# Scatters of normed rows two to a sequence, with three rooms for the rows, in a fused attention and mixture-of-experts kernel

### Which function is being tuned?

```python
x = x + cross_attention(layernorm(x), ctx, ctx)      # 16 heads of 16
h = layernorm(x)
probs = softmax(h @ router)                          # 8 experts
weights, indices = top_k(probs, 2)
norm_weights = softmax(weights)
x = x + sum over the two experts e of norm_weights[e] * ((silu(h @ gate[e]) * (h @ up[e])) @ down[e])
```

### What was edited?

`xn2` gets three rooms, taken by the group's number modulo three. The second norm waits for the scatters of the group three earlier. GpSimd's order in a group changes. Before it was four scatters, two scatters, `root2(g - 1)`, two scatters, `keep_x(g + 1)`, `root(g + 2)`. Afterwards two scatters stand at each of the four sequences: those of b 0 and 1 ahead of `root2`, those of b 2 behind `keep_x`, those of b 3 behind `root(g + 2)`. The early table uses the first half of the context buffer in place of two tiles of its own, and its steps 1 to 3 run at the end of group 14, step 4 and step 5 in the first two sequences of group 15.

```diff
-        xn2 = sb("xn2", [P, 2, GROUP, ROW])
+        xn2 = sb("xn2", [P, ROOMS, GROUP, ROW])                       # ROOMS = 3
...
-        early_rooms = (sb("early_past", [P, EARLY * EXPERTS]), sb("early_tiles", [P, EXPERTS * (TOKENS // P)]))
+        spare_ctx = ctxT_sb[:, 0].rearrange("p c t -> p (c t)")
+        early_rooms = (spare_ctx[:, 0:EARLY * EXPERTS], spare_ctx[:, 512:1024])
...
             def stage_a(g, u, core, prev, prev2, prev3, nxt, far):     # GpSimd
                 for b in range(GROUP):
                     if b == 3 and far:
                         root(g + 2)
-                    if b == 0 and prev3:
-                        write_rows(g - 3, 1 - u, 0)
+                    if prev3 and b < 2:
+                        write_rows(g - 3, 0, (2 * b, 2 * b + 2))
                     if b == 1:
-                        if prev3:
-                            write_rows(g - 3, 1 - u, 1, (0, 2))
                         if prev:
                             root2(g - 1)
-                        if prev3:
-                            write_rows(g - 3, 1 - u, 1, (2, GROUP))
                         if nxt:
                             keep_x(g + 1, 1 - u)
+                    if prev3 and b >= 2:
+                        write_rows(g - 3, 1, (2 * b - 4, 2 * b - 2))
...
-            def second_norm(g, u, pieces):
+            def second_norm(g, pieces):
                 wait(act, s_shift2, g + 1)
-                if not isinstance(g, int) or g > 1:
-                    wait(act, s_scat, BLANKS * 16 + (g - 1) * 2 * GROUP * 16)
-                normalise(xn2[:, u], x1, rstd2, shift2, pieces, s_norm2, cut=True)
+                if g >= ROOMS:
+                    wait(act, s_scat, BLANKS * 16 + (g - ROOMS + 1) * 2 * GROUP * 16)
+                normalise(xn2[:, g % ROOMS], x1, rstd2, shift2, pieces, s_norm2, cut=True)
...
-                    if b == 0 and g == EARLY_GROUPS + 2:
+                    if b == 3 and g == EARLY_GROUPS + 2:
+                        dve.wait_ge(s_v, g * GROUP + GROUP)
                         early_table(1)
-                    if b == 1 and g == EARLY_GROUPS + 2:
                         early_table(2)
-                    if b == 3 and g == EARLY_GROUPS + 2:
                         early_table(3)
+                    if b == 0 and g == EARLY_GROUPS + 3:
                         early_table(4)
-                    if b == 0 and g == EARLY_GROUPS + 3:
+                    if b == 1 and g == EARLY_GROUPS + 3:
                         early_table(5)
```

More of the change, by code:

```diff
@@ L39 @@
 STRIPS = 4
+ROOMS = 3
 EARLY_GROUPS = GROUPS - 4
@@ L151, in moe_attention @@
         edges = sb("edges", [P, TOKENS // P])
-        early_rooms = (sb("early_past", [P, EARLY * EXPERTS]), sb("early_tiles", [P, EXPERTS * (TOKENS // P)]))
-        late_rooms = (ctxT_sb[:, 0].rearrange("p c t -> p (c t)"), x_bo[:, 0].rearrange("p s d -> p (s d)"))
+        spare_ctx = ctxT_sb[:, 0].rearrange("p c t -> p (c t)")
+        early_rooms = (spare_ctx[:, 0:EARLY * EXPERTS], spare_ctx[:, 512:1024])
+        late_rooms = (spare_ctx, x_bo[:, 0].rearrange("p s d -> p (s d)"))
         expert_f, skipped, row_f = (sb(n, [P, TABLE]) for n in ("expert_f", "skipped", "row_f"))
@@ L384, in _ @@
             nc.gpsimd.iota(blank[:, TOKEN:ROW], pattern=[[0, 1]], base=TOKENS, channel_multiplier=1, **small).then_inc(s_const, 1)
-            nc.gpsimd.iota(xn2[:, :, :, TOKEN], pattern=[[GROUP * TOK, 2], [TOK, GROUP]], base=-2 * GROUP * TOK,
+            nc.gpsimd.iota(xn2[:, :, :, TOKEN], pattern=[[GROUP * TOK, ROOMS], [TOK, GROUP]], base=-ROOMS * GROUP * TOK,
                            channel_multiplier=1, **small).then_inc(s_const, 1)
@@ L404, in keep_x, with write_rows @@
                                         ALU.add).then_inc(s_xbo, 1)
-            def write_rows(g, u, half, part=(0, GROUP)):
+            def write_rows(g, half, part=(0, GROUP)):
                 wait(pool, s_route, g * ROUTE_STEPS + ROUTE_STEPS)
@@ L411, in write_rows @@
                         out=sorted_x[:, :], out_offset=bass.IndirectOffsetOnAxis(ap=slots_now[:, i:i + 1], axis=0),
-                        in_=xn2[:, u, i % GROUP, :], in_offset=None).then_inc(s_scat, 16)
+                        in_=xn2[:, g % ROOMS, i % GROUP, :], in_offset=None).then_inc(s_scat, 16)
             def stage_a(g, u, core, prev, prev2, prev3, nxt, far):
@@ L462, in behind_tile @@
                 if t in (0, 1):
-                    write_rows(GROUPS - 3, 1, t)
+                    write_rows(GROUPS - 3, t)
                 if t == 3:
@@ L466, in behind_tile @@
                 if t in (10, 11):
-                    write_rows(GROUPS - 2, 0, t - 10)
+                    write_rows(GROUPS - 2, t - 10)
                 if t in (16, 17):
-                    write_rows(GROUPS - 1, 1, t - 16)
+                    write_rows(GROUPS - 1, t - 16)
                 if t in (18, 19):
@@ L554, in project, with x1_swapped @@
                 product(bank[:, 0:D], [(attnT[:, c * P:(c + 1) * P], wo_sb[:, c, :]) for c in range(DC)]).then_inc(s_proj, 1)
-            def x1_swapped(g, u, c, bank):
+            def x1_swapped(g, c, bank):
                 if c == 0:
@@ L560, in x1_swapped @@
                 for b in range(GROUP):
-                    last = nc.tensor.transpose(bank[:, b * P:(b + 1) * P], xn2[:, u, b, c * P:(c + 1) * P], ident[:])
+                    last = nc.tensor.transpose(bank[:, b * P:(b + 1) * P], xn2[:, g % ROOMS, b, c * P:(c + 1) * P], ident[:])
                 last.then_inc(s_n2T, 1)
@@ L648, in stage_a @@
                         wait(pe, s_less, i * 2 + 2)
-                        x1_swapped(g - 1, 1 - u, b - 2, other_bank(i, 3))
+                        x1_swapped(g - 1, b - 2, other_bank(i, 3))
                     if b == 0 and prev2:
@@ L722, in behind_tile @@
                     wait(pe, s_x1, SEQS)
-                    x1_swapped(GROUPS - 1, 1, 0, work[:, 1, :])
+                    x1_swapped(GROUPS - 1, 0, work[:, 1, :])
                     places(GROUPS - 2, att)
                 if t == 9:
-                    x1_swapped(GROUPS - 1, 1, 1, work[:, 1, :])
+                    x1_swapped(GROUPS - 1, 1, work[:, 1, :])
                 if t == 10:
@@ L861, in stage_a @@
                     if b == 2 and prev:
-                        second_norm(g - 1, 1 - u, (0, 1, 2, 3))
+                        second_norm(g - 1, (0, 1, 2, 3))
                     if i == SEQS - 1:
@@ L910, in behind_tile @@
                 if t == 7:
-                    second_norm(GROUPS - 1, 1, (0, 1, 2, 3))
+                    second_norm(GROUPS - 1, (0, 1, 2, 3))
                 if t == 8:
@@ L1022, in route_shift, with route_first @@
                 assert steps.n == SHIFTED
-            def route_first(g, u):
+            def route_first(g):
                 steps = Steps(dve, s_route, g * ROUTE_STEPS, SHIFTED)
@@ L1028, in route_first, with route_second @@
                 steps.then(nc.vector.scalar_tensor_tensor(tied[:], logits[:], 0.0, over_group(first_rank), ALU.is_equal, ALU.mult))
-                steps.then(nc.vector.reduce_max(xn2[:, u, :, RANKS], tied[:], AX.X))
-                steps.then(nc.vector.tensor_tensor(picks[:, 0], tied[:], over_experts(xn2[:, u, :, RANKS]), ALU.is_equal))
-            def route_second(g, u):
+                steps.then(nc.vector.reduce_max(xn2[:, g % ROOMS, :, RANKS], tied[:], AX.X))
+                steps.then(nc.vector.tensor_tensor(picks[:, 0], tied[:], over_experts(xn2[:, g % ROOMS, :, RANKS]), ALU.is_equal))
+            def route_second(g):
                 steps = Steps(dve, s_route, g * ROUTE_STEPS, SHIFTED + 3)
@@ L1038, in route_second, with route_third @@
                 steps.then(nc.vector.reciprocal(share[:], total[:]))
-            def route_third(g, u):
+            def route_third(g):
                 steps = Steps(dve, s_route, g * ROUTE_STEPS, SHIFTED + 7)
@@ L1043, in route_third, with route_fourth @@
                 steps.then(nc.vector.tensor_tensor(tied[:], tied[:], over_group(first_rank), ALU.mult))
-                steps.then(nc.vector.reduce_max(xn2[:, u, :, RANKS + 1], tied[:], AX.X))
-                steps.then(nc.vector.tensor_tensor(picks[:, 1], tied[:], over_experts(xn2[:, u, :, RANKS + 1]), ALU.is_equal))
-            def route_fourth(g, u):
+                steps.then(nc.vector.reduce_max(xn2[:, g % ROOMS, :, RANKS + 1], tied[:], AX.X))
+                steps.then(nc.vector.tensor_tensor(picks[:, 1], tied[:], over_experts(xn2[:, g % ROOMS, :, RANKS + 1]), ALU.is_equal))
+            def route_fourth(g):
                 steps = Steps(dve, s_route, g * ROUTE_STEPS, SHIFTED + 11)
@@ L1064, in route_read_places, with route_rows @@
                 assert steps.n == PLACES_READ, steps.n
-            def route_rows(g, u):
+            def route_rows(g):
                 steps = Steps(dve, s_route, g * ROUTE_STEPS, PLACES_READ)
                 wait(dve, s_gexp, g + 1)
```

(44 more changed lines are left out.)

### Where does the old version spend its time?

One profiled execution on the slowest core, in us unless ns is written; L12 is line 12 of the kernel. 1 busy time (PEld: TensorE's weight loads), 2 busy tenths in 40 slices (PEclk: granted clock), 3 DMA queues, 4 the chain that ended last, 5 costly groups with the idle time before them and its releaser, 6 DMA issues.

```text
span 1301.5 us, 37901 instructions
## 1 busy us (share of the span) xinstructions
PE 1242.8 (95%) x13134; PEld 1058.1 (81%) x13135; DVE 689.8 (53%) x2038; ACT 699.3 (54%) x1106; POOL 424.9 (33%) x353
## 2 busy tenths in 40 slices
PE   6999999999999999889999999999999999999996
PEld 3666666666666666679999999999999999999996
DVE  2667777777777778854454333333333333333332
ACT  2666666666666665456654444445444445544443
POOL 2211333333333333224554322322222332222232
PEclk8999999999999999999999999999999999999999
DMA  4433444444444433224444343333333333333332
GB/s 118 136 115 117 146 145 135 144 146 146 147 146 147 121 109 97 87 40 83 79 91 75 50 54 50 50 50 52 49 49 49 51 50 50 51 50 49 49 51 35
DMA packets 177100, 112.53 MB, mean 86 GB/s; under 512 B 108864, under 2 KB 164160, under 8 KB 176992
## 3 DMA queue, kind: packets, MB, share of 16 engines
q1 hardware_dynamic: 149504, 72.91, 22.9%
q0 software_dynamic: 26400, 37.09, 16.2%
q10 hardware_dynamic: 1088, 1.05, 0.2%
HBM read 48.72 MB, written 45.46 MB: 72 GB/s over the span
## 4 chain that ended last, share of the span: by engine, by line
PE 87%; DVE 5%; issue 2%; ACT 2%; DMA 2%; SPq 0%; POOL 0%; ACTq 0%; DVEq 0%; POOLq 0%
PE banks L491 72%; PE banks L545 5%; PE banks L520 4%; PE banks L534 4%; ACT v_aug L824 1%; PE banks L497 1%; DMA out<-x_sb,token 1%; PE banks L561 1%; DVE att_rows L994 1%; PE banks L569 1%; DMA heads<-qT 1%; DVE row_max L981 1%; DVE q_less L988 1%; DVE stats L956 1%; DMA ctxT_sb<-in_ctx 1%
## 5 line engine op out<-in xcount | busy, mean ns | idle before, releaser
L444 POOL DMA_INDIRECT out<-x_sb,token x135 | 210.2, 1557 | 466.2 <-DVE x_sb L1269 358.1
L1258 DVE TENSOR_TENSOR qT<-qT,banks 128x512 f32<-128x512 f32 x135 | 93.0, 689 | 347.4 <-PE banks L491 346.8
L835 ACT ACTIVATE qT<-banks 128x512 f32<-128x512 f32 x135 | 80.6, 597 | 332.5 <-PE banks L491 327.3
L491 PEld LDWEIGHTS banks<-xnT,kT 128*128 128x128 f32 x2176 | 253.3, 192 | 3.8 <-issue 0.4
L491 PE MATMUL banks<-down_sb,qT 128*128 x1080 | 255.6, 380 | 0.8 <-DVE x_sb L1269 0.8
L491 PE MATMUL banks<-xnT,kT 128*128 128x128 f32 x2176 | 254.2, 275 | 0.0
L491 PEld LDWEIGHTS banks<-xnT,probs 128*128 128x128 f32 x2144 | 249.5, 192 | 4.4 <-DVE xnT L1253 0.9
L491 PE MATMUL banks<-xnT,probs 128*128 128x128 f32 x2144 | 250.7, 275 | 0.5 <-DVE xnT L1253 0.5
L491 PEld LDWEIGHTS banks<-down_sb,qT 128*128 128x128 f32 x1080 | 195.0, 191 | 21.9 <-issue 1.2
L981 DVE TENSOR_REDUCE row_max<-banks 128x16 f32<-128x2048 f32 x64 | 146.7, 2292 | 91.0 <-PE banks L520 78.2
L410 POOL DMA_INDIRECT sorted_x<-xn,slots_now x128 | 125.4, 980 | 137.9 <-DVE slots_now L1080 77.0
(11 more groups left out here) (156 smaller groups left out, 1526.6 us busy)
## 6 DMA issues: line engine op xcount, KB each, us to landing
xn<-sorted_x SPq DMA_DIRECT2D x544, 32.0 KB
x_sb<-in_x SPq DMA_DIRECT2D x16, 512.0 KB, 3.9
ctxT_sb<-in_ctx SPq DMA_DIRECT2D x16, 512.0 KB, 4.1
heads<-kT SPq DMA_DIRECT2D x128, 64.0 KB
heads<-qT SPq DMA_DIRECT2D x128, 64.0 KB, 2.3
out<-x SPq DMA_DIRECT2D x16, 512.0 KB, 3.4
gate_sb<-_L_ffn_kernel_gating_EDF SPq DMA_DIRECT2D x8, 512.0 KB, 4.7
up_sb<-in_L_ffn_kernel_up_EDF SPq DMA_DIRECT2D x8, 512.0 KB, 4.7
```

Of the source, the lines that this page charges most:

```text
L444: pool.indirect_dma_start(out=out[:, :], out_offset=bass.IndirectOffsetOnAxis(ap=token[:, v, :], axis=0), in_=ys[:, u, :], in_offset=None, ...
L491: last = nc.tensor.matmul(dst, lhsT, rhs, start=(i == 0), stop=(i == len(pairs) - 1))
L835: nc.scalar.activation(gatedT[:, u, :], score[:, u, :], ACT.Silu).then_inc(s_silu, 1)
L1258: nc.vector.tensor_tensor(fusedT[:, u, :], gatedT[:, u, :], score[:, 2 + u, :], ALU.mult).then_inc(s_fuse, 1)
```

### What were the times without the change?

| | before |
|---|---|
| time, median of 3 runs | 1304.42 us (1303.08 to 1304.93) |
| profiled execution, its own time | 1303.22 us |
| its span | 1301.5 us |
| TensorE (PE) busy | 1242.8 us, 95% |
| VectorE (DVE) busy | 689.8 us, 53% |
| ScalarE (ACT) busy | 699.3 us, 54% |
| GpSimd (POOL) busy | 424.9 us, 33% |
| PE, VectorE, ScalarE and GpSimd in 300.00 to 334.70 us, about one group of the first stage | 33.14, 26.00, 21.49 and 12.96 us |
| granted clock in that stretch | 1.00 |

### Faster or slower?

The edit cost 0.95% of the run time.

| | before | after |
|---|---|---|
| median | 1302.99 us (8 runs, 1301.0 to 1304.93) | 1315.39 us (7 runs, 1313.17 to 1317.54) |
| ratio, with its 95% interval | 1 | 1.0095 [1.0083, 1.0107] |
| span of the profiled execution | 1301.5 us | 1314.4 us |

A forecast was written before the change was run, and what follows sets the result against it. TensorE sets the first stage's pace, with short latency chains through VectorE. 1304.4 - 1 + 9 + 1 gave near 1313 us, told as 1311 since a fast landing was as likely as not; range 1301.5 to 1321.

The forecast's parts named there:

- The chain: Groups 4 to 14: last two scatters behind root land late, delaying VectorE's cast and q_less; TensorE's transposes held 0.8 us each.
- The rule of the step: First-stage transposes: q_less ending 1.4 us later holds TensorE 0.8 us; a 2 us landing gives 0.3, 3.5 us gives 1.8.
- The size of the wait: Before the slots' write: landing 2.5 us after issue, eleven times, 9 us; 3 us if landing takes 2, 20 if 3.5.
- The early table: End of group 14: the table's steps put about 1 us more in VectorE's way.
- What it took away: ScalarE's second norm: its two waits for scatters, 1.7 us in all, vanish; 1 us counted saved, part being hidden.
- The way to the other side: End of a group: two scatters land within 1.7 us, nobody waits, head loads get more room, 1302 us; faster had chance 0.16.

### Why was the prediction right in its direction and mechanism, and wrong in four sizes?

**The main cause.** The changed kernel takes 1315.39 us in place of 1302.99. The change issues the last two scatters of a group at the end of that group, right behind `root(g + 2)`. VectorE may write the slots of the next group, in one tile, only when they have landed, and that write stands in its order ahead of the subtraction (`q_less`) that TensorE's transposes need. So nine times, in groups 4 to 12, VectorE waits 1.0 to 3.6 us for a DMA, 17.8 us in all, and TensorE with it. With a second room for the slots and every scatter left in its new place the kernel takes 1302.44 us in place of 1315.39: 12.9 us of the measured loss of 12.4 (the rest of the change nets out near zero). With still one tile for the slots, but the old order of the scatters and the last two right behind `keep_x`, 15.0 us or more ahead of the write, it takes 1302.66 us.

**The chain.** The prediction had said that in the group it read, group 9, two scatters behind `root` are issued by 328.7 us, that the write of the slots (a cast), the subtraction and the transposes come in that order, and that the transposes have 0.6 us of slack. All of that holds: the last scatter's issue ends at 328.54, and in that group a wait of 1.49 us makes the interval from the first sequence to the second 0.7 us longer. The rule of the step, wait less 0.6, gives 0.9.

**The size of the wait.** The prediction took 2.5 us from the end of the issue to the landing, eleven times the same, and so 9 us. Measured are 2.3 to 2.7 us in five groups and 3.7 to 5.3 in four; in groups 13 and 14 the cast comes 2.0 and 2.7 us after the issue by itself and does not wait. It then took 2 us off its own sum of 1313, because a landing of 2 us was as likely as not; none of the nine was as fast. What was not seen is the load of 512 KB of weights, issued at 327.3 us between the two scatters. With those loads put in other sequences the landing takes 1.6 to 2.3 us in seven groups of nine, the waits fall from 17.8 to 8.2 us in all and the kernel takes 1303.65 us. In groups 11 and 12 it still takes 3.2 and 3.1 us without the load; why is open. The Trainium skill ("DMA: Bandwidth & Descriptors", "Anatomy of one DMA — SWDGE (gpsimd) path") gives about 2.0 us as the fixed cost of one DMA issued by GpSimd, most of it the confirmation of the last write. Counted from the end of the issue, the trace without the load agrees with it roughly in those seven groups. The trace with the load does not in four, where it is 3.7 to 5.3 us: group by group the landing takes 0.3 to 2.2 us longer with the load than without.

**The clock.** The prediction priced a wait by the time that TensorE is held. In groups 11 and 12 TensorE idled for 2.0 and 2.9 us at full clock and then ran at the lower level, 1.2 GHz, for part of the next matmuls (granted 0.81 and 0.76 in the two stretches of 4 us at the end of group 11's wait and behind it, 0.76 and 0.82 for group 12's). The two intervals from the first sequence to the second grew by 3.8 and 4.8 us for waits of 3.0 and 3.6. All nine grew by 14.9 us in the trace; by the medians of the runs the wait is worth 12.9 us. The prediction had 9.

**The early table.** The prediction put the new places of the table's steps at 1 us, with no row behind it. This part of the change alone costs 4.5 us (1307.55 against 1303.05 us). What the term left out is who waits behind VectorE: the fourth sequence of group 14 is followed at once by a row maximum on which TensorE waits, and the table's steps ahead of it now take 3.5 us in place of 2.0. TensorE idles 1.88 us there and 0.36 before. Step 5 stands ahead of such a row maximum too, two sequences later, where TensorE idles 2.7 us; from the second to the fourth sequence of group 15 it takes 18.9 us in place of 17.1. The clock falls in this group in both kernels, for longer in the changed one (granted 0.50 in 546 to 550 us and in 566 to 570 us; in the kernel before 0.58 in 538 to 542 us and 0.63 in 554 to 558 us).

**What it took away.** The prediction had 1 us for the second norm's waits for scatters, which the third room removes. With GpSimd's old order and the new table, the kernel with three rooms takes 1305.54 us and with two 1307.55, 2.0 us more. The traces of the two show 1.3 us of it at the two places of the waits, so the term was too small by 0.3 to 1.0 us.

**What was missed.** With fewer scatters ahead of it `keep_x`, GpSimd's addition of x and the bias, begins earlier: 0.08 us after VectorE's row maximum of the third sequence in group 10 (378.07 against 377.99 us), and 0.40 us after it in group 11 of the kernel before (411.39 against 410.99), where it stands behind a scatter. That shortens a routing step on VectorE that comes right behind that row maximum. Its group of instructions in 60 to 540 us of the kernel before, with the total us and the mean of one in ns behind the bar:

```profile
L1042 DVE TENSOR_TENSOR tied<-rest,second 128x32 f32<-128x32 f32 x13 | 7.0, 540 | 0.0
```

And this is the changed one:

```profile
L1042 DVE TENSOR_TENSOR tied<-rest,second 128x32 f32<-128x32 f32 x13 | 3.6, 281 | 0.0
```

The timeline of the kernel before shows what runs beside it.

```profile
410.41 0.97 POOL L410 DMA_INDIRECT sorted_x<-xn,slots_now  x1 [0.30 <-issue]
...
410.99 2.29 DVE L981 TENSOR_REDUCE row_max<-banks 128x16 f32<-128x2048 f32 x1 [0.84 <-DVE share L1038]
...
411.39 2.39 POOL L403 TENSOR_TENSOR x_bo<-x_sb,bo_sb 128x1024 f32<-128x1024 f32 x1
...
413.20 0.65 DVE L1042 TENSOR_TENSOR tied<-rest,second 128x32 f32<-128x32 f32 x1
```

GpSimd's addition ends at 413.78, VectorE's step, which takes 0.28 us in the changed kernel, at 413.85. Even those 0.28 us end 0.05 us after the addition; in the last groups, where no addition runs beside it, the same step takes 0.18 and 0.19 us. The Trainium skill ("GPSIMD Engine Reference", "Key points") says that GpSimd shares its SBUF interfaces with VectorE and contends with VectorE's instructions that have two SBUF inputs. This step has two, and the trace agrees; the row maximum, which reads PSUM, takes 2.29 us beside the same addition and without it. With the scatters in the old order but for keep_x's place the kernel took 1302.66 us, with the old order 1305.54, and the time from the third to the fourth sequence is 9.3 and 9.7 us in most groups. The prediction has no such term.

**The sum.** Predicted were -1, +9 and +1, 9 us, told as 1311 against 1304.4. The medians give -2.0 for the third room, -3.1 for keep_x, +4.5 for the table and +12.9 for the wait, 12.3 us together, where 12.4 were measured. That these four add up proves nothing, as they are the steps of one path from the kernel before to the changed one. The two losses were put 7.4 us too low and the gains 4.1 us too low, so more than half of the error cancelled: the forecast's 1311 is nearer to 1315.39 than its terms deserved, and that was luck.

**The way to the other side.** It was two scatters landing within 1.7 us, so that nobody waits. With the weight loads out of the way the landing was 1.6 to 1.7 us in four groups of nine, and the kernel was level with the one before (1303.65 us, ratio 1.0000). The condition was nearly met there; in the changed kernel, with the loads, it was met in no group.

### What carries over to other kernels?

When work is moved later in a loop, look for the next reader or writer of everything that it holds, not only of the buffer that got more rooms: here the rows had three rooms and their addresses one. Price the landing of a DMA by what is in flight at that moment, from the queue's own rows, and add what the clock takes when a wait on TensorE's path is long. Small steps of a side computation belong where the engine is seen to idle ahead of them, and an addition on one engine can hold up a step of another that reads nothing of it.

### What did the runs show of the hardware that was not expected?

A scatter of 128 rows of 1,044 bytes to DRAM landed 1.6 to 3.2 us after the end of its issue without a weight load in flight and 2.3 to 5.3 us with one of 512 KB, issued between it and the one ahead of it. TensorE's clock fell after idle stretches of 2.0 and 2.9 us, while idle stretches of 1.56 us in group 4 and 1.83 us in group 5 cost no clock (1.00 in 160 to 168 us and in 196 to 200 us). A step of VectorE with two SBUF inputs that overlapped GpSimd's addition ended within 0.1 us of the end of that addition and took up to 0.68 us, where it takes 0.18 or 0.19 without an addition beside it.
